# Odd F tiles of the last three blocks multiplied whole in float32, the even ones split on VectorE, and the last two results in another buffer

## The diff under test

In the F items of blocks 5, 6 and 7 the odd tiles (f = 1 and 3) are no longer split. ScalarE writes their gelu to Hf in SBUF, no longer in place in PSUM, and one float32 product with the unsplit weights U2F takes the place of the two float32r products with HH and HL. U2F is loaded once by an additional transfer into the last third of Sg, and GpSimd clears the part of it that is not needed. Of the even tiles VectorE makes both parts, save the low part of block 6's first tile, which stays on GpSimd. The low part of the last R item goes from GpSimd to VectorE. The results of blocks 6 and 7 are written to Sg instead of CB, and their adds no longer wait for the transfers of blocks 4 and 5.

```diff
@@ -71,7 +71,9 @@
     def __init__(self, kind, blk, ex, f, last):
         self.kind, self.blk, self.ex, self.f, self.last = kind, blk, ex, f, last
         self.cols = GROUPS[blk][1] * P if kind == "G" else BLK
-        self.inplace = kind in "AG" or (kind == "F" and blk >= LATE and f % 2 == 1)
+
+        self.whole = kind == "F" and blk >= LATE and f % 2 == 1
+        self.inplace = kind in "AG"
 
 
 class Order:
@@ -189,6 +191,8 @@
 
         ps = [ctx.enter_context(nc.psum_tensor(f"ps{i}", [P, BLK], F32)) for i in range(8)]
         WBH, WBL = [WBH0, WBH1], [WBL0, WBL1]
+
+        U2F = Sg[:, NG - 1, :]
         zb, ob, ab = ps[0:NZ], ps[NZ:NZ + NO], ps[NZ + NO:8]
 
         def S(name):
@@ -208,6 +212,7 @@
         f_wex = [sem(f"f_wex{i}") for i in range(4)]
         f_gx, f_gu, f_gd = [[sem(f"{n}{i}") for i in range(NR)] for n in ("f_gx", "f_gu", "f_gd")]
         f_gate = [sem(f"f_gate{i}") for i in range(8)]
+        f_u2 = sem("f_u2")
         f_out = [sem(f"f_out{i}") for i in range(NBLK)]
         s_zero = sem("s_zero")
         s_warm = sem("s_warm")
@@ -316,6 +321,7 @@
         fill_c = {c0: 0, c0 + 1: 1, c0 + 4: 2, c0 + 6: 3}
         split_wc = {c0 + 2: (0, 0), c0 + 3: (0, 512), c0 + 4: (1, 0), c0 + 5: (1, 512)}
         split_v1, stack_u2, split_v2 = c0 + 9, c0 + 10, c0 + 11
+        whole_u2 = pos["S", NBLK - 1, 1, 1].k + 2
         fold, folded = c0 + 13, c0 + 14
 
 
@@ -342,11 +348,15 @@
                 n_prod[it.n] = len(n_prod) + 1
             if it.kind == "R":
                 n_gated[it.n] = len(n_gated) + 1
+            if it.whole:
+                it.hi_act = it.lo_pool = False
+                lo[it.n] = s_down, it.n + 1
+                continue
             it.hi_act = it.kind in "BS" or (it.kind in "AG" and it.k % (8 if it.k < 16 else 4) != 0) or (
-                it.kind == "F" and (it.f == 1 if it.blk >= LATE else it.k % 2 == 1)) or (it.kind == "R" and it.ex % 4 != 3)
+                it.kind == "F" and it.blk < LATE and it.k % 2 == 1) or (it.kind == "R" and it.ex % 4 != 3)
             it.lo_pool = (it.kind == "B" and it.k % 4 == 1) or (
-                it.kind == "F" and (not it.inplace if it.blk >= LATE else it.k % 2 == 1)) or (
-                it.kind == "R" and it.ex % 4 != 1) or (it.kind == "S" and it.blk // 2 == 1)
+                it.kind == "F" and ((it.blk, it.f) == (LATE + 1, 0) if it.blk >= LATE else it.k % 2 == 1)) or (
+                it.kind == "R" and it.ex % 4 != 1 and (it.blk, it.ex) != (NBLK - 1, 7)) or (it.kind == "S" and it.blk // 2 == 1)
             if it.hi_act:
                 n_hi_act += 1
                 hi[it.n] = s_hi_act, n_hi_act
@@ -509,6 +519,9 @@
             if user[:2] == ("A", "half"):
                 user = "A", 4 * user[2] + 3
             return ab_done.of(user)
+
+        def out_place(b):
+            return CB[:, b % 2, :] if b < NBLK - 2 else Sg[:, b % 2, :]
 
         def q_bank(b):
             if b == NBLK - 1:
@@ -710,10 +723,13 @@
                         e.dma_start(ST[:, slot, 0:DN], wc_d[:, UP:UP + DN]).then_inc(f_st[slot], 16)
                     else:
                         e.dma_start(ST[:, slot, 0:FW], wf_d).then_inc(f_st[slot], 16)
+                if k == whole_u2:
+                    e.wait_ge(*hidden(pos["S", NBLK - 1, 1, 1]))
+                    e.dma_start(U2F, wf_d[:, 544:1056]).then_inc(f_u2, 16)
                 if k in add_y:
                     b = add_y[k]
                     e.wait_ge(*ab_done.of(("y", b)))
-                    e.dma_start(out_d[:, b * BLK:b * BLK + BLK], CB[:, b % 2, :]).then_inc(f_out[b], 16)
+                    e.dma_start(out_d[:, b * BLK:b * BLK + BLK], out_place(b)).then_inc(f_out[b], 16)
                 if LAG <= k < len(items) + LAG and items[k - LAG]:
                     it = items[k - LAG]
                     if it.kind == "B" and it.last and it.blk % 4 == 3 and it.ex < 7:
@@ -929,6 +945,12 @@
                 elif it.new:
                     e.wait_ge(*o_free(it.u - NO))
                     e.wait_ge(s_wd, 4)
+                if it.whole:
+                    e.wait_ge(s_u2, 5)
+                    e.wait_ge(*hidden(it))
+                    e.matmul(bk[:, :], U2F[:, it.f * P:it.f * P + P], Hf[:, it.n % NS, :], start=it.new,
+                             stop=it.last).then_inc(s_down, 1)
+                    return
                 w = low_weights(it)
                 e.wait_ge(*hi[it.n])
                 e.matmul(bk[:, :], w, HH[:, hs, :], start=it.new, stop=False)
@@ -1495,9 +1517,9 @@
                 if k in add_y:
                     b = add_y[k]
                     e.wait_ge(*small.of(("y", b)))
-                    if b >= 2:
+                    if 2 <= b < NBLK - 2:
                         e.wait_ge(f_out[b - 2], 16)
-                    e.scalar_tensor_tensor(out=CB[:, b % 2, :], in0=ab_bank(("y", b))[:, :], scalar=col("b2"),
+                    e.scalar_tensor_tensor(out=out_place(b), in0=ab_bank(("y", b))[:, :], scalar=col("b2"),
                                            in1=XT[:, b, :], op0=ALU.add, op1=ALU.add).then_inc(s_ab, 1)
                 if k < len(items) and items[k] and items[k].kind in "BS":
                     it = items[k]
@@ -1514,7 +1536,7 @@
                     e.wait_ge(*lo[it.n - NS])
                     e.tensor_tensor(Hf[:, it.n % NS, :], zb[it.z[0] % NZ][:, :], gate_place(it.ex),
                                     ALU.mult).then_inc(s_gated, 1)
-                if 1 <= k <= len(items) and items[k - 1]:
+                if 1 <= k <= len(items) and items[k - 1] and not items[k - 1].whole:
                     it = items[k - 1]
                     c = slice(0, it.cols)
                     h, f, l = HH[:, it.n % NH, c], hidden_place(it), HL[:, it.n % NH, c]
@@ -1567,6 +1589,10 @@
                     e.wait_ge(*w_hi.of(("C", i, a)))
                     e.tensor_tensor(WCL[:, o:o + 512], ST[:, i, a:a + 512], WCH[:, o:o + 512].bitcast(F32),
                                     ALU.subtract).then_inc(s_w_lo, 1)
+                if k == whole_u2 + 2:
+
+                    e.wait_ge(f_u2, 16)
+                    e.memset(U2F.rearrange("p (f r c) -> p f r c", f=4, r=4)[:, :, 3, :], 0.0).then_inc(s_u2, 1)
                 if k == stack_u2:
                     u2 = ST[:, 1, 544:1056].rearrange("p (f r c) -> p f r c", f=4, r=4)
                     e.wait_ge(f_st[1], 16 * st_count["C", 3])
```

## The program it belongs to

```python
def _L1_ffn_ref(x, U1, V1, b1, U2, V2, b2):
    P = jnp.einsum('bsd,dr->bsr', x, U1)               # rank 32
    H = jax.nn.gelu(jnp.einsum('bsr,rf->bsf', P, V1) + b1)   # 512 wide
    Q = jnp.einsum('bsf,fr->bsr', H, U2)
    return jnp.einsum('bsr,rd->bsd', Q, V2) + b2
...
x = x + _L0_ffn_ref(_L0_cond_ref(x, cond_1024, ...), ...)
x = x + _L1_ffn_ref(_L1_cond_ref(x, ...), U1, V1, b1, U2, V2, b2)
```

## Where the time went without the edit

| what | us |
| --- | --- |
| median of 3 executions (896.37 to 897.49) | 897.24 |
| the profiled execution's own time | 896.77 |
| its span | 895.0 |
| PE busy over the span | 870.2 |
| PE busy in 850.00 to 873.50 | 23.08 of 23.50 |
| PE busy in 873.50 to 888.70 (the F items of blocks 5 to 7) | 12.21 of 15.20 |
| DVE, ACT and POOL busy there | 13.59, 11.42, 10.26 |
| PE busy in 888.70 to 895.00 | 0.69 of 6.30 |

### One profiled run, no edit

One profiled execution on the slowest core, in us unless ns is written; L12 is line 12 of the kernel. 1 busy time (PEld: TensorE's weight loads), 2 busy tenths in 40 slices (PEclk: granted clock), 3 DMA queues, 4 the chain that ended last, 5 costly groups with the idle time before them and its releaser, 6 DMA issues.

```text
span 895.0 us, 12608 instructions
## 1 busy us (share of the span) xinstructions
PE 870.2 (97%) x3838; PEld 689.7 (77%) x3838; DVE 685.7 (77%) x1096; ACT 577.0 (64%) x1034; POOL 408.0 (46%) x379
## 2 busy tenths in 40 slices
PE   8999999999999999999999999999999999999996
PEld 5678888788888888888888888888888677777773
DVE  7767777878689786686686686686666887998887
ACT  6878887765555455555555555555555678989895
POOL 7447785125256352252252252252232326755464
PEclk9999999999999999999999999999999999999999
DMA  8589982023022112012012012011010069162650
GB/s 307 180 265 283 313 283 88 1 86 133 23 73 109 37 48 83 1 47 83 1 48 82 1 48 83 1 47 48 1 48 0 1 120 166 45 171 62 151 106 36
DMA packets 35828, 82.96 MB, mean 93 GB/s; under 512 B 4400, under 2 KB 14256, under 8 KB 33840
## 3 DMA queue, kind: packets, MB, share of 16 engines
q1 hardware_dynamic: 35760, 82.15, 30.2%
HBM read 71.13 MB, written 6.83 MB: 87 GB/s over the span
## 4 chain that ended last, share of the span: by engine, by line
PE 81%; DVE 8%; ACT 3%; issue 3%; DMA 2%; POOL 1%; SPq 0%; DVEq 0%; ACTq 0%
PE ps L900 17%; PE ps L919 17%; PE ps L905 17%; PE ps L954 8%; PE ps L956 8%; PE ps L949 8%; DVE HL L1528 2%; PE ps L936 1%; PE ps L934 1%; DMA CWB<-scratch 1%; DVE HH L1525 1%; ACT HH L1046 1%; DVE Hf L1515 1%; POOL HL L1609 1%; DVE Hf L1508 1%
## 5 line engine op out<-in xcount | busy, mean ns | idle before, releaser
L1040 ACT ACTIVATE Sg<-ps 128x512 f32<-128x512 f32 x288 | 171.7, 597 | 245.2 <-PE ps L919 244.8
L1508 DVE TENSOR_TENSOR Hf<-ps,Sg 128x512 f32<-128x512 f32 x288 | 197.9, 688 | 146.6 <-ACT Sg L1040 94.8
L1609 POOL TENSOR_TENSOR HL<-Hf,HH 128x512 fp32r<-128x512 f32 x136 | 181.6, 1342 | 173.0 <-ACT HH L1046 156.3
L1046 ACT ACTIVATE HH<-Hf 128x512 fp32r<-128x512 f32 x346 | 216.4, 625 | 19.3 <-DVE Hf L1508 11.5
L1528 DVE TENSOR_TENSOR HL<-Hf,HH 128x512 fp32r<-128x512 f32 x242 | 214.2, 885 | 4.2 <-ACT HH L1046 3.2
L900 PE MATMUL ps<-XHL,WBH 128*128 128x512 f32 x512 | 203.5, 398 | 0.3 <-DVE Hf L1508 0.3
L919 PE MATMUL ps<-XHL,WBH 128*128 128x512 f32 x512 | 202.2, 395 | 0.0
L905 PE MATMUL ps<-XHL,WBL 128*128 128x512 f32 x512 | 202.0, 395 | 0.0
L1624 POOL TENSOR_TENSOR XT<-XT,TMP 128x512 f32<-128x512 f32 x64 | 84.2, 1315 | 248.5 <-DVE TMP L1382 248.5
L900 PEld LDWEIGHTS ps<-XHL,WBH 128*128 128x128 f32 x512 | 96.1, 188 | 24.6 <-DVE Hf L1508 1.6
L919 PEld LDWEIGHTS ps<-XHL,WBH 128*128 128x128 f32 x512 | 96.0, 188 | 23.1
(11 more groups left out here) (267 smaller groups left out, 1331.8 us busy)
## 6 DMA issues: line engine op xcount, KB each, us to landing
CWB<-scratch SPq DMA_DIRECT2D x68, 256.0 KB, 6.9
CWB<-scratch SPq DMA_DIRECT2D x15, 1024.0 KB, 4.6
GWD<-expert_down SPq DMA_DIRECT2D x21, 576.5 KB, 4.5
GWU<-expert_up SPq DMA_DIRECT2D x21, 514.0 KB, 5.2
ST<-in_wb_dram SPq DMA_DIRECT2D x8, 768.0 KB, 6.4
GX<-XT SPq DMA_DIRECT2D x68, 64.0 KB, 3.0
XT<-in_x_dram SPq DMA_DIRECT2D x8, 256.0 KB, 6.4
expert_up<-GWU SPq DMA_DIRECT2D x4, 512.0 KB, 3.5
```

The lines of the kernel that those rows point to most:

```text
L1040: e.activation(Sg[:, it.n % NG, :], zb[z % NZ][:, :], ACT.Silu).then_inc(s_act, 1)
L1046: e.activation(HH[:, it.n % NH, 0:it.cols], hidden_place(it), ACT.Copy).then_inc(s_hi_act, 1)
L1508: e.tensor_tensor(Hf[:, it.n % NS, :], zb[z % NZ][:, :], Sg[:, it.n % NG, :], ALU.mult).then_inc(s_prod, 1)
L1609: e.tensor_tensor(HL[:, it.n % NH, :], Hf[:, it.n % NS, :], HH[:, it.n % NH, :].bitcast(F32), ALU.subtract).then_inc(s_lo_pool, 1)
```

## Measured

Run time stayed within half a per cent, down by 0.25%.

The changed kernel takes 895.37 us (median of 20 executions, 893.78 to 897.83), the kernel before 897.68 us (20 executions, 896.02 to 899.26). The ratio is 0.9975, with a 95% interval of 0.9967 to 0.9982, that is 1.6 to 3.0 us off. The profiled execution took 895.53 us, with a span of 893.1 us against 895.0 us.

The account below looks back on a forecast made before the run. TensorE was taken to bound the kernel up to about 873.5 us, and nothing alone in the last F items. The buffer's 0.97 us plus the stage's 1.2 us made 2.2 us off, 895.0 us, range 893.7 to 896.6.

Parts of the forecast that it names:

- The last add waits 0.97 us for block 5's output transfer, and a buffer of its own removes that: At the kernel's very end: with its own buffer the last add starts at about 890.8 instead of 891.74, 0.97 us off.
- The stage ends its last F product 1.2 us sooner: In the last F items: walking through the slots with fixed durations puts the last F product about 1.2 us before 888.7.
- TensorE gets 6 x 0.44 = 2.6 us more work: F stage: six float32 products at 0.9 us, each against two products of 0.23 us, add 2.6 us of TensorE.
- That work falls into about 3 us of waits that vanish: F stage: waits for in-place tiles (1.8 us) and GpSimd's low parts (0.9 and 1.1 us) can go, some 3 us.
- a gelu now waiting for the whole product of four items earlier: F stage: a new wait of ScalarE's gelus, included in the walk that gave 1.2 us; no size of its own.
- TensorE becomes the bound: F stage: TensorE limits the stage after the change, so more than the forecast 2.2 us off is unlikely.
- PSUM banks come free sooner, at the gelu: F stage: TensorE gets its PSUM banks back sooner, already at the gelu; no size of its own.
- The way to the other side, the longer products adding 2.6 us: F stage: longer products make gelus and banks wait, only 0.97 us is won back, about 898.9 us; no separate chance given.

## Review

### Why the prediction came out right, and what it had wrong

The main cause of the measured gain is the pair of changes in the last twelve F tiles. The six odd tiles lose their splits, and VectorE uses the time to make the even tiles' low parts, which leaves GpSimd nearly idle. From the first of their gelus to the end of their last product it takes 12.21 us, not 13.95 us. With both of these changes and the old buffer the kernel reached 0.9975 (0.9965 to 0.9986) of the time before, the same as the whole change. With the float32 products alone (the low parts on GpSimd) the stage took 14.36 us and the kernel 1.0003 of the time before; with the low parts on VectorE alone (the odd tiles split) 15.58 us and 1.0010. Each half needs the other.

Point by point:

- *The last add waits 0.97 us for block 5's output transfer, and a buffer of its own removes that.* The wait was there in the profiled execution, and the buffer removes it: put alone into the kernel before, it gave 0.9987 (0.9976 to 0.9998) of the time, where 0.97 us would be 0.9989. But this term, called the surest and counted as separate from the rest, is the step that failed, in two ways. It was read from one execution in which the transfer took 2.67 us from issue to landing; in six of the eight traces it took 2.0 us, and with that the wait would be about 0.33 us (an estimate), or 0.9996, which the interval holds too. And it is not separate: with the old buffer kept and the F stage changed, the last add did not wait at all. The stage widens the distance from block 5's add to block 7's copy from 0.53 to 1.08 us, enough for a transfer of 2.0 us. In the changed kernel the buffer is worth nothing that was measured (0.9975 with it and without); in an execution with a transfer of 2.7 us it would save some 0.3 to 0.4 us (an estimate).
- *The stage ends its last F product 1.2 us sooner.* The direction was right; the term was mis-sized and measured 1.74 us. One thing that a walk with fixed durations leaves out is that VectorE's copies from SBUF to SBUF depend on GpSimd: the seven of the stage fell from a mean of 0.70 to 0.57 us, 0.9 us in all. Its low parts took 0.69 us each before (from PSUM) and after (from SBUF, with GpSimd idle). How much of the 0.5 us the shorter copies make was not isolated.
- *TensorE gets 6 x 0.44 = 2.6 us more work.* Measured: a float32 product holds TensorE 0.86 us in the chain and the pair it replaces 0.46, so 2.4 us; the busy time over the span rose from 870.2 to 872.5 us. The price came out right by luck. It was read from four matmul instructions at the very start of the kernel, 0.9 us apart, taken for four float32 products. The code issues two there (`WARM = 2`), each recorded as two instructions, so that a product took about 1.8 us there. In the F stage the two instructions of a product start 0.43 us apart. Two errors, half the instructions and twice their duration, cancel. Why they took twice as long at the start the rows do not show: the granted clock stands at 1.00 there as well.
- *That work falls into about 3 us of waits that vanish.* In the change the waits of 1.8 and 0.9 us in front of TensorE's products vanished, and 1.1 us of the gelus' waits became 1.4 us for the float32 products that read Hf, which the forecast had as "a gelu now waiting for the whole product of four items earlier". But the float32 product removes only the first of them: with it and with GpSimd's low parts, TensorE's up products waited 0.1 us, its low products 1.3 us for GpSimd. That wait went only with the low parts' move to VectorE, which the forecast does not name as work of VectorE: without the float32 product that move filled VectorE, 15.04 of 15.58 us.
- *TensorE becomes the bound.* Shown: 12.06 of 12.21 us busy, and with half of each float32 product the stage fell to 11.16 us and the kernel to 0.9963 of the time before.
- *PSUM banks come free sooner, at the gelu.* True in the code, but no gain by itself: with only the odd gelus moved out of PSUM the kernel took 1.0036 (1.0023 to 1.0049) of the time before and the stage 17.06 us, since VectorE then read both operands from SBUF beside a working GpSimd, at 1.57 us (median) a low part and not 0.69. The up products' waits did fall, from 1.8 to 0.9 us, but the low products' waits for GpSimd rose from 0.9 to 3.8 us. What the earlier banks would bring without that stays open.
- *The way to the other side, the longer products adding 2.6 us.* It did not happen in the change; the kernel with the products alone went part of that way, with a stage 0.41 us longer than before.

The total, 2.2 us off as forecast and 2.2 us measured (0.9975 of 897.7), is thus right in part by offset: a stage gain put 0.5 us too low, and a buffer term that the buffer does not earn in this company and that a long transfer had made some 0.6 us too large (an estimate). In the two profiled executions stage and tail together lost 2.7 us and the span 1.9 us; the difference is a later start of the stage, which varies by up to 1.9 us among the traces.

### What to carry to other kernels

When several engines share the small work around TensorE and none is full, look at pairs of moves. Taking work from one engine (here the odd tiles' splits from VectorE) may pay only with a second move that fills the gap, and each alone may cost time. Before you move elementwise work on SBUF between VectorE and GpSimd, ask what the other engine does at that moment; here it paid to leave VectorE's operand in PSUM while both ran. Ask of a buffer that removes a wait whether the rest of the change already removes it, and whether the wait has the same length in other executions: a transfer's landing time read once is one sample. And before you take the price of an instruction from the trace, compare the count of its rows with the code: one product may be two rows.

### What the runs showed of the hardware

In these traces VectorE and GpSimd block each other on SBUF. The timeline of the kernel before (start us, duration us):

```profile
875.20 1.28 POOL L1609 TENSOR_TENSOR HL<-Hf,HH 128x512 fp32r<-128x512 f32 x1 [0.36 <-DVE HH L1525]
...
875.50 1.26 DVE L1525 CAST HH<-Hf 128x512 fp32r<-128x512 f32 x1 [0.38 <-ACT Hf L1033]
```

The copy, 0.42 us when GpSimd is idle, ends at 876.76, 0.28 us after GpSimd's instruction (876.48). It seems to have waited for its end: the four other copies of the stage that overlap an instruction of GpSimd also end 0.28 to 0.29 us after it, and the remaining two take 0.42 us. The subtraction of two SBUF operands grows from 0.69 to 1.57 us (median) in the same way, and with its tile in PSUM it stays at 0.69 us. When VectorE starts first, it is GpSimd's instruction that grows, from 1.28 to 1.64 us. The kernel with only the odd gelus out of PSUM:

```profile
886.17 0.68 DVE L1528 TENSOR_TENSOR HL<-Hf,HH 128x512 fp32r<-128x512 f32 x1
886.33 1.64 POOL L1609 TENSOR_TENSOR HL<-Hf,HH 128x512 fp32r<-128x512 f32 x1 [1.62 <-DVE HH L1525]
```

The Trainium skill, "SBUF — State Buffer", section "SBUF: two separate sides", describes such a lock: the port pair that VectorE and GpSimd share belongs to one instruction for its whole length, and VectorE asks for it in a two-port mode, or with two SBUF inputs while GpSimd's instruction reads SBUF. The durations here agree with it, also in that the operand in PSUM escapes.

A float32 product of 512 columns is two instructions in the trace, 0.86 us together in the chain, 3.7 times the 0.23 us of a float32r product, at a granted clock of 1.00 of full speed (2.4 GHz). The Trainium skill, "FP8 and Floating Point Precision", section "TensorE Precision Notes", has true float32 in four passes. The ratio measured is near that; the trace shows no passes, only the two instructions.
